# An attention block with a feed-forward on eight cores: the order of the first loads and projections

**Profiler page.** One profiled execution on the slowest core, in us unless ns is written; L12 is line 12 of the kernel. 1 busy time (PEld: TensorE's weight loads), 2 busy tenths in 40 slices (PEclk: granted clock), 3 DMA queues, 4 the chain that ended last, 5 costly groups with the idle time before them and its releaser, 6 DMA issues.

```text
span 76.0 us, 1569 instructions; the slowest of 8 cores (75.2 to 76.0 us)
## 1 busy us (share of the span) xinstructions
PE 67.4 (89%) x587; PEld 44.5 (59%) x587; DVE 50.7 (67%) x114; ACT 40.5 (53%) x80; POOL 28.7 (38%) x39
## 2 busy tenths in 40 slices
PE   1999999999987999999998999979999699999800
PEld 1999868555443443334444553639888378898300
DVE  4555028669679698988999959454567972594720
ACT  0620052552548987888668857694633192466300
POOL 5949101200400059999999903000033755000000
PEclk9999999999999999999999999999999999999999
DMA  0798942533459700998000000000000000040022
GB/s 3 211 164 316 309 125 84 169 103 114 162 31 166 224 2 2 138 174 112 0 4 0 9 0 0 0 0 0 9 0 0 0 0 0 0 138 9 0 75 72
DMA packets 5944, 5.56 MB, mean 73 GB/s; under 512 B 560, under 2 KB 5168, under 8 KB 5936
## 3 DMA queue, kind: packets, MB, share of 16 engines
q1 hardware_dynamic: 3744, 3.41, 15.4%
q0 software_dynamic: 1328, 1.18, 11.5%
q10 hardware_dynamic: 864, 0.85, 3.7%
HBM read 4.52 MB, written 0.52 MB: 66 GB/s over the span
## 4 chain that ended last, share of the span: by engine, by line
PE 61%; DVE 21%; issue 5%; ACT 4%; POOL 2%; ACTq 2%; DVEq 0%; POOLq 0%
PE banks L923 11%; PE banks L945 9%; PE banks L781 8%; PE banks L854 7%; DVE neg_max L424 7%; PE banks L937 6%; PE banks L795 3%; PE banks L893 3%; PE banks L726 3%; DVE largest L440 2%; PE banks L761 2%; DVE xn L385 2%; PE banks L798 2%; ACTq L212 2%; DVE stats L360 2%
## 5 line engine op out<-in xcount | busy, mean ns | idle before, releaser
L424 DVE TENSOR_REDUCE neg_max<-banks 128x2 f16<-128x512 f32 x32 | 20.6, 691 | 3.1 <-PE banks L781 3.0
L615 ACT ACTIVATE probs<-banks 128x1024 f32<-128x1024 f32 x16 | 16.3, 1019 | 0.5 <-PE banks L816 0.5
L781 PE MATMUL banks<-k_stack,q_stack 64*128 64x256 f16 x64 | 10.9, 274 | 1.3 <-DVE neg_max L424 0.6
L816 PE MATMUL banks<-q_aug,k_stack 64*128 64x256 f16 x64 | 10.5, 274 | 0.0
L923 PE MATMUL banks<-xt_h,w 128*128 128x256 f16 x48 | 9.2, 273 | 0.5 <-DVE xt_l L466 0.5
L854 PE MATMUL banks<-probs,v_pad 128*32 128x256 f32 x128 | 9.2, 387 | 0.0
L923 PE MATMUL banks<-xt_l,w 128*128 128x256 f16 x48 | 9.2, 273 | 0.0
L609 ACT ACTIVATE q_aug<-banks 128x256 f16<-128x256 f32 x16 | 6.1, 383 | 5.5 <-PE banks L798 5.3
L781 PEld LDWEIGHTS banks<-k_stack,q_stack 64*128 64x128 f16 x64 | 3.6, 94 | 9.1 <-DVE neg_max L424 7.5
L945 PE MATMUL banks<-ident 128*128 128x128 f32 x34 | 6.8, 393 | 1.7 <-POOL ones L270 1.7
L640 ACT ACTIVATE probs<-banks 128x256 f32<-128x256 f32 x12 | 4.6, 380 | 6.1 <-PE banks L923 5.5
(11 more groups left out here) (84 smaller groups left out, 107.4 us busy)
## 6 DMA issues: line engine op xcount, KB each, us to landing
x<-in_x SPq DMA_DIRECT2D x2, 256.0 KB, 5.1
out<-x SPq DMA_DIRECT2D x4, 128.0 KB, 2.3
w<-in_wg POOLq DMA_DIRECT2D x1, 384.0 KB, 7.0
w<-in_wu POOLq DMA_DIRECT2D x1, 384.0 KB, 6.5
w<-in_wd POOLq DMA_DIRECT2D x1, 384.0 KB, 8.5
ctx_f<-in_ctx_t ACTq DMA_DIRECT2D x2, 128.0 KB, 5.2
wq_f<-in_wq SPq DMA_DIRECT2D x1, 256.0 KB, 5.8
wv_f<-in_wv SPq DMA_DIRECT2D x1, 256.0 KB, 7.6
```

The source lines that it names most:

```text
L424: nc.vector.tensor_reduce(neg_max[s % NEG_MAXES][:, :, HALF * e], bank(MAX_BANK[e]).rearrange("q (h k) -> q h k", h=NT), AXX, ALU.max, neg ...
L615: nc.scalar.activation(probs[b][:, p].rearrange("k e j q -> k e (j q)"), banks[:, first:first + 2, :], ACT.Exp).then_inc(pair_exp, 1)
L781: last = nc.tensor.matmul(bank(MAX_BANK[e])[:, N * h:N * (h + 1)], q_stack[b][half(e), column(b, p), P * h:P * (h + 1)], k_stack[b][half(e ...
L816: last = nc.tensor.matmul(bank(SCORE_BANK[s % 2] + e)[:, N * k:N * (k + 1)], k_stack[b][half(e), column(b, p), P * k:P * (k + 1)], q_aug[s ...
```

**Starting point.**

- median of 3 runs: 78.14 us (78.04 to 78.29)
- span of the profiled execution, slowest core: 76.0 us (cores 75.2 to 76.0)
- TensorE matmul busy: 67.4 us (89%)
- VectorE busy: 50.7 us (67%)
- ScalarE busy: 40.5 us (53%)
- GpSimd busy: 28.7 us (38%)
- chain that ended last: TensorE 61%, VectorE 21%, issue 5%, ScalarE 4%
- mean granted clock of the profiled core: 0.998

**Computes.**

```python
# x (16, 256, 256), ctx (16, 256, 192); 16 heads of 16; hidden size 768
Q = heads(layernorm(x) @ Wq); K = heads(ctx @ Wk); V = heads(ctx @ Wv)
attn = softmax(Q @ K.T * 16 ** -0.5)
x = x + merge(attn @ V) @ Wo + bo
h = silu(layernorm(x) @ Wg.T / 127) * (layernorm(x) @ Wu.T / 127)
x = x + h @ Wd.T / 127
```

**Change tried.** K's weights move from ScalarE's queue to second place on the sync queue; Wq moves to ScalarE's queue, third; x of batch 1 is now fourth on the sync queue, behind Wv. There are 9 warm-ups instead of 17. TensorE does both whole key chunks, then the transposes of x, then the rest of the keys, Q, and the values of batch 0, all before the keys of batch 1. The transposed x of batch 0 goes to two banks, and ScalarE and VectorE copy one half each. K and V of the two batches get other banks. VectorE takes the statistics of batch 1 ahead of the first `k_l`, and makes batch 1's `k_l` inside step 0, behind the first maxima. ScalarE makes `k_h` of chunk 1 after the DMAs of `q_h`, and copies V ahead of the keys of batch 1. GpSimd clears `neg_max` only when the first x is normalised.

```diff
 SQ_STEPS = 2 + 1 + 2
-WARM_UPS = 17
+WARM_UPS = 9
 TWO_ONES = float.fromhex("0x1.0078000000000p-7")
...
-        XT_BANK = (7, 7)
-        KP_BANK = ((3, 5), (2, 3))
+        XT_BANK = ((7, 6), (7, 7))
+        KP_BANK = ((3, 5), (5, 6))
         QP_BANK = ((2, 4), (4, 4))
-        VP_BANK = (5, 6)
+        VP_BANK = ((0, 1), (5, 6))
         BRIDGE_BANK = 6
...
         xn2_done, xt2_ready, xt2_hi, xt2_lo = sem("xn2_done"), sem("xt2_ready"), sem("xt2_hi"), sem("xt2_lo")
-        xt_ready, xt_copied, xt_full = sem("xt_ready"), sem("xt_copied"), sem("xt_full")
+        xt_ready, xt_copied, xt_other, xt_full = sem("xt_ready"), sem("xt_copied"), sem("xt_other"), sem("xt_full")
         k_ready, k_hi, k_lo = sem("k_ready"), sem("k_hi"), sem("k_lo")
...
             load_x(0)
-            sp.dma_start(w_f["q"][:], wq).then_inc(w_loaded["q"], 16)
+            sp.dma_start(wk_f[:], wk).then_inc(w_loaded["k"], 16)
+            sp.dma_start(w_f["v"][:], wv).then_inc(w_loaded["v"], 16)
             load_x(1)
-            for n, w in (("v", wv), ("o", wo)):
-                sp.dma_start(w_f[n][:], w).then_inc(w_loaded[n], 16)
+            sp.dma_start(w_f["o"][:], wo).then_inc(w_loaded["o"], 16)
             sp.dma_start(bo_bc[:], bo.partition_broadcast(P)).then_inc(bo_loaded, 16)
...
             rstd_of(0)
+            pool.wait_ge(xn_done, 1)
             for padded in neg_max:
...
+            def copy_xt_other():
+                dve.wait_ge(xt_ready, DK)
+                nc.vector.tensor_copy(xt[0][:, 1, :], bank(XT_BANK[0][1])[:, 0:N]).then_inc(xt_other, 1)
+
             def k_low(b, c):
...
             normalise(0, 0)
-            k_low(0, 0)
-            k_low(0, 1)
+            copy_xt_other()
             dve.wait_ge(x_loaded[1], 16)
...
                 tile_stats(1, 1, t)
+            k_low(0, 0)
             q_low(0, 0)
             aggregate(1)
+            k_low(0, 1)
+            normalise(1, 1)
             q_low(0, 1)
-            normalise(1, 1)
-            second_k_low()
...
                 reduce_max(s)
+                if s == 0:
+                    second_k_low()
                 if s == 2:
...
         def _(act):
-            def copy_xt(b):
-                act.wait_ge(xt_ready, b + 1)
-                nc.scalar.activation(xt[b][:].rearrange("p k t -> p (k t)"), bank(XT_BANK[b]), ACT.Copy).then_inc(xt_copied, 1)
+            def copy_first_xt():
+                act.wait_ge(xt_ready, 1)
+                nc.scalar.activation(xt[0][:, 0, :], bank(XT_BANK[0][0])[:, 0:N], ACT.Copy).then_inc(xt_copied, 1)
+
+            def copy_second_xt():
+                act.wait_ge(xt_ready, NB * DK)
+                nc.scalar.activation(xt[1][:].rearrange("p k t -> p (k t)"), bank(XT_BANK[1][0]),
+                                     ACT.Copy).then_inc(xt_copied, 1)
...
                 act.wait_ge(v_ready, b + 1)
-                first, last = VP_BANK
+                first, last = VP_BANK[b]
                 nc.scalar.activation(v_pad[:, NT * b:NT * (b + 1), :, 0:HD],
...
             act.dma_start(ctx_f[0][:, 0, :], ctx_t[0][:, 0, :]).then_inc(ctx_loaded[0], 16)
-            act.dma_start(wk_f[:], wk).then_inc(w_loaded["k"], 16)
             act.dma_start(ctx_f[0][:, 1, :], ctx_t[0][:, 1, :]).then_inc(ctx_rest_loaded, 16)
+            act.dma_start(w_f["q"][:], wq).then_inc(w_loaded["q"], 16)
             act.dma_start(ctx_f[1][:], ctx_t[1]).then_inc(ctx_loaded[1], 16)
...
             nc.scalar.activation(ident16[:], ident[:], ACT.Copy).then_inc(ident16_ready, 1)
-            copy_xt(0)
+            copy_first_xt()
             k_high(0, 0)
-            k_high(0, 1)
             q_high(0, 0)
...
                 place(act, q_stack[0], q_h[0], r, q_half, slice(0, 1))
+            k_high(0, 1)
             q_high(0, 1)
-            second_k_high()
-            copy_xt(1)
             act.wait_ge(pads_ready, 2)
             v_copy(0)
+            second_k_high()
+            copy_second_xt()
...
         def _(pe):
-            def transpose_x(n, psum):
-                pe.wait_ge(xn_done, n + 1)
+            def transpose_x(b):
+                pe.wait_ge(xn_done, b + 1)
                 for k in range(DK):
                     for t in range(NT):
-                        last = nc.tensor.transpose(bank(psum)[:, N * k + P * t:N * k + P * (t + 1)],
-                                                   xn[n][:, t, P * k:P * (k + 1)], ident[:])
-                last.then_inc(xt_ready, 1)
+                        last = nc.tensor.transpose(projected(XT_BANK[b], k)[:, P * t:P * (t + 1)],
+                                                   xn[b][:, t, P * k:P * (k + 1)], ident[:])
+                    last.then_inc(xt_ready, 1)
...
                 for k in range(DK):
+                    if b == 0 and k == 1:
+                        pe.wait_ge(xt_other, 1)
                     last = nc.tensor.matmul(projected(QP_BANK[b], c), w_f["q"][:, k, P * c:P * (c + 1)], xt[b][:, k, :],
...
                 if b == 1:
-                    pe.wait_ge(v_copied, 1)
+                    pe.wait_ge(k_lo, DK + 1)
...
                 for t in range(NT):
-                    nc.tensor.matmul(bank(VP_BANK[t])[:, 0:D], ctx_f[b][half(t), 1, P * t:P * (t + 1)],
-                                     w_f["v"][half(t), 1, :], start=starts[t], stop=not starts[t])
+                    last = nc.tensor.matmul(bank(VP_BANK[b][t])[:, 0:D], ctx_f[b][half(t), 1, P * t:P * (t + 1)],
+                                            w_f["v"][half(t), 1, :], start=starts[t], stop=not starts[t])
+                if not starts[NT - 1]:
+                    last.then_inc(v_ready, 1)
...
-                last = nc.tensor.matmul(bank(VP_BANK[t])[:, 0:D], ctx_f[b][:, 0, P * t:P * (t + 1)],
+                last = nc.tensor.matmul(bank(VP_BANK[b][t])[:, 0:D], ctx_f[b][:, 0, P * t:P * (t + 1)],
                                         w_f["v"][:, 0, :], start=start, stop=not start)
-                if t == NT - 1:
+                if t == NT - 1 and not start:
                     last.then_inc(v_ready, 1)
...
                     pe.wait_ge(q_half if s == 0 else q_stacked[b], 16 * 3)
+                if s == 0:
+                    pe.wait_ge(v_copied, 1)
                 if s > 0:
...
                 pe.wait_ge(max_copied, s + 1)
-                if s == 0:
+                if s == 1:
+                    pe.wait_ge(q_lo, DK + 1)
                     pe.wait_ge(k_lo, DK + 1)
-                elif s == 1:
-                    pe.wait_ge(q_lo, DK + 1)
                     pe.wait_ge(v_copied, NB)
-                else:
+                elif s > 1:
                     pe.wait_ge(pair_exp, s - 1)
...
             keys_wait(0)
-            keys_whole(0, 0)
-            transpose_x(0, XT_BANK[0])
-            keys_whole(0, 1)
+            for c in range(DK):
+                keys_whole(0, c)
+            transpose_x(0)
             pe.wait_ge(ctx_rest_loaded, 16)
...
                 project_q(0, c)
+            values_wait(0)
+            for t in range(NT):
+                values_whole(0, t, True)
+            values_rest(0, (False, False))
             keys_wait(1)
-            keys_whole(1, 1)
-            values_wait(0)
-            values_whole(0, 0, True)
-            pe.wait_ge(q_lo, 1)
-            keys_whole(1, 0)
+            for c in range(DK):
+                keys_whole(1, c)
             keys_rest(1)
-            values_rest(0, (False, True))
-            transpose_x(1, XT_BANK[1])
-            values_whole(0, 1, False)
+            transpose_x(1)
```

**Predicted.** The prediction took the kernel before the step loop to be bound by a chain, not by throughput. Its sum was 78.14 - 1.9 (earlier first scores) + 0.6 (k_l in the loop) = 76.8 us, range 75.9 to 78.0.

**After the run.** The edit cost 1.2% of the run time.

The changed kernel takes 79.13 us (78.70 to 79.77, 5 runs) against 78.29 us (78.04 to 78.39, 5 runs) for the kernel before in the same comparison: ratio 1.012, 95% interval 1.0087 to 1.0153. Forecast were 76.8 us and a range of 75.9 to 78.0; the measured time lies above it.

What follows compares the result with a forecast made beforehand.

Steps and rivals of the forecast that it cites:

- the half rate: Before the step loop: TensorE stays slower after the warm-up gap, stretching keys, transposes and project_q about 1.5 us; 78.5 us, slower 0.07.
- Earlier keys and transposes: Before the step loop: nine warm-ups and earlier K weights start the transposes near 7.6 instead of 8.91, gaining 1.3 us.
- The split copy of x transposed: Between transposes and project_q: splitting the copy of x^T over two engines gains another 0.2 us.
- The late x of batch 1: Before the loop: x lands near 9.7, its stats (0.74 us) precede the first k_l; q_l ends near 11.3, not 12.60.
- First scores at 14.0 to 15.2: End of the opening chain: batch 1's keys wait for both k_l, near 12.1; first score matmuls previously came at 15.92.
- The k_l inside the loop: Behind the first reduction: the second k_l, 0.69 us on VectorE, costs up to that much; 0.6 us in the sum.
- What is carried to the end: Later steps: they have the same work, so what is gained at their start should reach the end.

**Why the prediction was wrong.**

**The main cause.** The new order of the first projections takes 0.9 us more on every core between the start of project_q and the first exponentials, and the 0.8 us that nine warm-ups give on the average core never reaches the slowest one. With 17 warm-ups and x of batch 1 ahead of Wv put back, which takes away both the half rate and the late load, the kernel still took 79.25 us, ratio 1.0111 to the kernel before; over the runs its mean core is 0.6 us slower than before (76.43 against 75.83) and its slowest 0.8 (77.08 against 76.29). The 0.9 us has two parts. Between the start of project_q and the first score matmuls there are 6.2 us where the kernel before has 5.5. And between the first score matmuls and the first exponentials there are 7.25 us instead of 7.03, on all cores. The earlier start of project_q gives back only 0.16 us in that kernel (9.68 against 9.84 on average).

**The part of it that was shown by undoing it.** In both kernels batch 1's keys stand ahead of the first scores, but now they wait for k_l of chunk 1. ScalarE makes the k_h for that only after issuing two DMAs of q_h, 1.25 us. With k_h of chunk 1 back ahead of them (and 17 warm-ups and the early x as well) the 6.2 us became 5.7 and the ratio went from 1.0111 to 1.0056. The kernel before made both k_h first, and its VectorE had both k_l done ahead of q_l. The other 0.2 us of this stretch lies in TensorE's own line, where no wait is recorded, and was not taken apart; nor was the 0.22 us behind the first scores undone alone.

**Earlier keys and transposes: they came on six cores, and 1.3 us was too much.** The prediction had the warm-ups end near 5.3 to 5.7 us, K's weights land at 6.7 and the transposes start near 7.6, against 8.91 on the slowest core before. The warm-ups ended at 5.87 on six cores, at 5.41 and 5.62 on two. On six cores the transposes started at 6.95 to 7.58, on the two others at 8.44 and 9.20. The 1.3 us compares a typical core after the change with the slowest one before: on average over the eight cores the transposes went from 8.19 to 7.65 us, a gain of 0.54. It is the slowest core that is timed, and that one lost. Over the runs the mean core went from 76.52 us with 17 warm-ups to 75.73 with nine, the slowest from 77.10 to 77.16: the distance between them grew from 0.6 to 1.4 us.

**The split copy of x transposed: not on the chain.** The prediction put the copy on the chain and took 0.2 us for sharing it between two engines. In the kernel before the chain does not run over it: TensorE goes from the transposes over the other key chunk and the rest of the keys to project_q without a wait (from 8.91 to 10.42 us on the slowest core), and the copy is done beside them. So there were no 0.2 us to take off. Whether an unsplit copy would have held project_q in the new order was not tried.

**The half rate was named as the danger, and came.** Its price was put at 78.5 us and its chance at a part of 7%. With nine warm-ups the two key chunks took 2.04 and 2.05 us on two of eight cores of the profiled execution, and 1.03 on every core with 17. With nine warm-ups and nothing else changed, the kernel before took 79.64 us, with the granted clock of one core at 0.50 after TensorE had waited from 5.87 to 7.97 us for K's weights. The Trainium skill ("TensorE: Matmul & The Clock Gate", Part 1) has the clock set by how busy the engine has been recently, at a phase that doesn't start with the kernel, so that the moment of the change varies from run to run. The traces agree: in one execution of the changed kernel a core ran its keys from 5.95 us on in 1.10 us, and another from 7.36 on in 2.05. Such a cost belongs in the likeliest case: in none of five executions did the slowest core of the changed kernel come below 76.6 us, though the fastest was at 75.0 or below in each.

**The late x of batch 1: the step was right, its size off.** The prediction had it near 9.7 us; the statistics began between 9.65 and 11.85 us, at 11.4 or later on four cores, and k_l waits behind them. On three of these project_q to first score took 6.8 to 7.2 us instead of 6.2. Putting the load back in front of Wv gave 79.05 us against 79.13, within the uncertainty: on the two cores with the half rate, the slowest ones, that stretch was 6.2 us in spite of it, since project_q itself came late there and the wait for k_h covered the load. The Trainium skill ("DMA: Bandwidth & Descriptors", Issuing engines are not separate DMA queues) says that transfers started by different engines run on the same 16 DMA engines and interleave. The traces agree: Wq, moved to the other queue, took 5.7 to 7.5 us to land on the eight cores instead of 4.5 to 6.2, and on three cores project_q waited 0.26 to 0.65 us for it, so choosing a queue moved the waiting from one load to another.

**First scores at 14.0 to 15.2: the step that failed.** They came at 14.34 to 17.48, on average 15.78 against 15.33 before. The prediction had the keys of batch 1 wait for both k_l, near 12.1, 4.5 us behind the transposes' start at 7.6. It left out that the second k_h stands behind the two DMA issues: on the three cores with neither a late load nor the half rate the wait was over 4.9 to 5.0 us behind the transposes' start. And it took no price for the wait: it did not set the stretch from project_q to the first score, 5.5 us before, against the new one, 6.2. Its sum then took 1.9 us of gain up to here, the difference from 15.92 to the early edge of its own range; the middle, 14.6, gives 1.3, and 77.4 us in place of 76.8. Measured was a loss of 0.45 on average and of 1.6 on the slowest core.

**The k_l inside the loop: right direction, too large.** 0.6 us were subtracted; the loss is 0.22. VectorE has the 0.68 us of work between the maxima of the first and the second step, which end 3.60 instead of 3.11 us after the first score. The third step's score matmuls then take 0.61 instead of 0.40 us on TensorE. Most of the rest falls into VectorE's idle time ahead of the third step, whose reductions start 3.85 us after the first score in both kernels. The prediction called VectorE the limit here; in both kernels the chain from the second step's scores to the fourth's runs over TensorE, and those 0.2 us of its score matmuls are the loss.

**What is carried to the end.** That a shift at the start of the steps reaches the end undiminished was right, but from the first exponentials on: from there to the start of the last additions into x it is 49.1 us on every core of all eight kernels measured. From the first scores to the end of the span both kernels have 60.2 us, and that is luck: the 0.22 us lost ahead of the first exponentials is offset by the last stage, from the start of the last additions to the end of the span, 3.83 us on average after the change and 4.07 before. With nine warm-ups that stage took 3.83 to 3.94 us in all four kernels, with 17 it took 4.07 to 4.15. So in the profiled executions about 0.2 us of what nine warm-ups give lies in that stage; why was not found.

**What to carry to other kernels.**

When the metric is the slowest of several cores, look at the first stage on every core of the trace: a change that moves a wait from a fixed filler (warm-ups) to a load gives on average what it seems to, but it trades a narrow spread for a wide one, and the time follows the late edge. When the order of work ahead of the critical consumer is changed, follow each new wait back through the other engines' program order; DMA issues stand in that order and hold an engine, here for 1.25 us. Compare stretches between two fixed events (project_q to first score, first score to first exponentials) before and after: they separate a cost of order, which every core has, from a cost of arrival.

**What was not expected of the hardware.**

TensorE's rate can rise while it stands still and fall while it works. In the kernel before with nine warm-ups, core 2 ran all 18 warm-up passes at the low rate (4.21 us, 0.23 each) to 5.87 us, stood still, and ran its first keys at 7.97 at the high one (0.67 us for two passes) and four transposes from 8.91 on in 0.66 us. Then, without a break since 9.40, it ran project_q, from 11.35 on, in 2.80 us at a granted clock of 0.50. On core 1 of the changed kernel the keys took 2.05 us, half rate, while the record of the granted clock reads 1.00 in the same stretch, so for the first microseconds the durations of like matmuls show the rate and the record does not. Landing times of the same load differ widely between cores of one execution: K's weights took 3.7 to 6.0 us, and x of batch 1 7.5 to 9.7 us.
